# A decoder block in one kernel: constants on two queues and a split of the biases at the front, the shared gate product ahead of the last routed tile, and a new order on ScalarE and VectorE within a step

**Trace summary.** The page is one execution under the profiler, slowest core; times in us unless marked ns, Lnnn a source line. Parts: engine busy times, 40 slices in busy tenths (PEclk is TensorE's granted clock), DMA queues, the critical chain, the costliest instruction groups (busy, mean ns, idle before and its releaser), DMA issues.

```text
span 1439.6 us, 32777 instructions
## 1 busy us (share of the span) xinstructions
PE 1329.7 (92%) x10494; PEld 1121.9 (78%) x10495; DVE 866.5 (60%) x2243; ACT 621.0 (43%) x1103; POOL 569.5 (40%) x826
## 2 busy tenths in 40 slices
PE   2699999999999986799999999999999997999995
PEld 1477777777777775678888888888888886888884
DVE  3577777777777663445454545454454455676767
ACT  0466656665566552233333333333333333444443
POOL 0235656566656654312222222222222233434444
PEclk9799999999999996799999999999999999999998
DMA  7344554455554422423222222222222225555553
GB/s 196 110 139 142 172 170 162 155 175 168 158 160 140 128 75 87 141 49 75 64 68 64 68 64 68 64 68 64 68 64 68 64 76 169 176 166 165 173 158 125
DMA packets 200944, 167.99 MB, mean 117 GB/s; under 512 B 113869, under 2 KB 160723, under 8 KB 200851
## 3 DMA queue, kind: packets, MB, share of 16 engines
q1 hardware_dynamic: 179186, 122.87, 30.7%
q0 software_dynamic: 12960, 35.54, 7.1%
q10 hardware_dynamic: 8704, 8.39, 1.7%
HBM read 83.19 MB, written 64.91 MB: 103 GB/s over the span
## 4 chain that ended last, share of the span: by engine, by line
PE 68%; DVE 8%; POOL 7%; issue 7%; ACT 4%; DMA 3%; SPq 1%; POOLq 0%; ACTq 0%; DVEq 0%
PE ps L1126 36%; PE ps L1183 13%; PE ps L1144 5%; POOL expert_rows L493 3%; PE ps L1013 3%; PE ps L1015 2%; PE ps L1017 2%; DMA expert_rows<-area,posr 2%; DVE area L760 2%; POOL nrm L474 1%; POOL area L507 1%; PE ps L1049 1%; DVE area L857 1%; PE ps L1085 1%; ACT wall L553 1%
## 5 line engine op out<-in xcount | busy, mean ns | idle before, releaser
L1126 PE MATMUL ps<-area,wall 128*128 128x256 f16 x4944 | 566.4, 275 | 18.8 <-DMA area<-x_cols 7.2
L1126 PEld LDWEIGHTS ps<-area,wall 128*128 (+1 forms) x4944 | 485.1, 99 | 84.2 <-issue 17.0
L941 DVE SCALAR_TENSOR_TENSOR area<-area,ps 128x1024 f32<-128x1024 f32 x71 | 86.7, 1221 | 196.4 <-ACT area L662 185.3
L1183 PE MATMUL ps<-wall,area 128*128 x1704 | 197.8, 273 | 4.1 <-issue 2.8
L1183 PEld LDWEIGHTS ps<-wall,area 128*128 128x128 f16 x1704 | 165.2, 98 | 27.8 <-issue 8.7
L530 POOL DMA_INDIRECT expert_out<-area,dest x142 | 139.2, 980 | 80.9 <-POOL dest L525 50.0
L654 ACT CAST area<-area 128x1024 f16<-128x1024 f32 x71 | 74.2, 1045 | 207.6 <-DVE area L935 207.6
L525 POOL TENSOR_TENSOR dest<-second,area 128x2 uint32<-128x2 uint32 x71 | 14.2, 199 | 369.2 <-ACT area L658 333.0
L493 POOL DMA_INDIRECT expert_rows<-area,posr x128 | 128.5, 1004 | 32.5 <-issue 32.5
L938 DVE TENSOR_TENSOR area<-area 128x1024 f16<-128x1024 f32 x71 | 87.0, 1226 | 80.1 <-ACT area L654 80.1
L662 ACT ACTIVATE area<-ps 128x1024 f32<-128x1024 f32 x71 | 72.7, 1024 | 140.9 <-PE ps L1126 140.9
(11 more groups left out here) (155 smaller groups left out, 1979.4 us busy)
## 6 DMA issues: line engine op xcount, KB each, us to landing
area<-expert_out SPq DMA_DIRECT2D x64, 256.0 KB, 4.0
area<-in_wunits SPq DMA_DIRECT2D x54, 256.0 KB, 3.6
area<-in_xT SPq DMA_DIRECT2D x32, 256.0 KB, 2.6
area<-in_x SPq DMA_DIRECT2D x32, 256.0 KB, 2.8
area<-in_cT SPq DMA_DIRECT2D x32, 256.0 KB, 3.3
area<-in_ctxt SPq DMA_DIRECT2D x32, 256.0 KB, 3.0
x_rows<-area SPq DMA_DIRECT2D x32, 256.0 KB
x_cols<-area SPq DMA_DIRECT2D x32, 256.0 KB, 3.2
```

The source lines that it names most:

```text
L941: v.scalar_tensor_tensor(out=tthg, in0=tthg, scalar=1.0, in1=g_ps, op0=ALU.add, op1=ALU.mult).then_inc(thg_s, 1)
L1126: last = mm(acc_ps[:, hch * TR:(hch + 1) * TR], wunit(e, w * DC + ch, pw, hch * P, (hch + 1) * P), xT[:, at:at + TR], start=ch == 0 and k ...
L1183: last = mm(ty_ps[:, h, :], thT[c.slot(2)][:, pa, at:at + P], wdown(ec, hch, pw), start=hch == 0 and k == 0, stop=hch == HC - 1 and k == 2)
```

**Old kernel.**

| | us |
|---|---|
| median of 3 runs | 1441.73 (1440.65 to 1441.78) |
| profiled execution | 1441.73 |
| its span | 1439.6 |

**Computes.**

```python
def _L0_attn_ref(x, B_w, C_w, gate_w, gate_b, log_decay):
    Bu_proj = einsum('bls,ds->bld', einsum('bld,sd->bls', x, B_w), C_w)
    h = exclusive_scan(sigmoid(log_decay), Bu_proj)        # along the 128 rows
    return sigmoid(x @ gate_w.T + gate_b) * h
def _L0_xattn_ref(encoder_hc, decoder_hq, w_sim, b_sim, W_qv, b_qv):
    Sim = hc @ w1 [rows] + hq @ w2 [columns] + (hc * w3) @ hq.T + b_sim
    hq_hat = softmax(Sim, 2) @ hq
    hc_bar = softmax(max(Sim, 2), 1) @ hc
    return concat([hc, hq_hat, hc * hq_hat, hc * hc_bar]) @ W_qv + b_qv
def _L0_ffn_ref(x, router_w, experts_bias, w1, w3, w2, sw1, sw3, sw2):
    shared_out = (silu(x @ sw1) * (x @ sw3)) @ sw2
    top 2 of 8 experts by x @ router_w.T + experts_bias, softmax of the two as weights
    return weighted sum over the two experts of (silu(x @ w1) * (x @ w3)) @ w2  + shared_out
x = _layernorm(x + _L0_attn_ref(x, ...))
x = _layernorm(x + _L0_xattn_ref(x, ctx_1024, ...))
x = _layernorm(x + _L0_ffn_ref(x, ...))
```

**Modification.** At the front, the constants are issued in a new order, the second set from two queues (SyncE's and ScalarE's); the biases are split on one partition by ScalarE and GpSimd, and each part is moved to its row by a DMA; the powers of the decay are transposed after the first product; VectorE's other constants are worked out in step 1; the eight stores of padding rows go to steps 8 to 15; the first two weight units are cast after the first tanh. In a step, ScalarE copies `x2T` first and projects the query ahead of the second normalization, and VectorE multiplies by `apow` ahead of the row sums. At the end, TensorE does the shared gate product of pair 4 ahead of the last tile's down product; summing a pair lags one step behind where it was, VectorE takes the shared pair's products ahead of it, three steps take a second pair, one more column block is loaded ahead, and VectorE subtracts the last low part in GpSimd's place. The diff, cut to its core:

```diff
-        NK1, NK2 = 7, 13
+        K1 = [(decay[:, 0, :], log_decay), (bias_in[:, 0:D], gate_b), (bias_in[:, D:2 * D], b_qv), (ident[:, :], c_ident),
+              (Bw_sb, Bw), (CwT_sb, CwT), (gm[:, :, 0:D], gwT.rearrange("(c p) n -> p c n", p=P))]
+        K2 = [(tri[:, :], c_tri), (wsim_sb[:, :, :], w_sim), (bsim_sb[:, :], b_sim.partition_broadcast(P)),
+              (w1row, w_sim1.partition_broadcast(P)), (Wqv_sb, W_qv.rearrange("(c p) n -> p c n", p=P)),
...
+        NK1, NK2 = len(K1), len(K2)
...
+        LAST = NP - FILL
+        EXTRA = (6, 12, 18)
+
+        def ready(t):
+
+            return max(t - 1, 0) + sum(k < t for k in EXTRA)
+
+        def summed(t):
+            if t == LAST:
+                return range(ready(t), NP)
+            return range(ready(t), ready(t + 1))
+
...
-            sp.dma_start(ident[:, :], c_ident).then_inc(k1_in, 16)
+            for dst, src in K1:
+                sp.dma_start(dst, src).then_inc(k1_in, 16)
             load_xT(0)
...
+            for dst, src in K2[:5]:
                 sp.dma_start(dst, src).then_inc(k2_in, 16)
...
+            for u in range(2):
+                sp.dma_start(stage[u], wunits[u]).then_inc(w_in[u], 16)
...
-            sp.wait_ge(pad_s, 2)
-            for i in range(E):
-                sp.dma_start(xs[E * REGION + i * TR:E * REGION + (i + 1) * TR, :].rearrange("(h p) d -> p h d", h=2), padrow[:, :, :]) \
...
-            for u in range(2):
-                sp.dma_start(stage[u], wunits[u]).then_inc(w_in[u], 16)
...
+                if SPARE <= i < SPARE + E:
+                    sp.wait_ge(pad_s, 2)
+                    n = E * REGION + (i - SPARE) * TR
+                    sp.dma_start(xs[n:n + TR, :].rearrange("(h p) d -> p h d", h=2), padrow[:, :, :]).then_inc(spare_out, 16)
...
+            for t in range(LAST + 1):
+                if t + FILL + 3 < NP:
+                    load_cx(t + FILL + 3)
+                for m in ([0] if t == 0 else [k + 1 for k in summed(t)]):
...
+            for k in range(2):
+                pool.wait_ge(part_s, k + 1)
+                g.tensor_tensor(bias_in, bias_in, bias_part[k], ALU.subtract).then_inc(rest_s, 1)
...
+            for t in range(LAST + 1):
+                f = t + FILL
+                for n, k in enumerate(summed(t)):
+                    if n == 1 and t < LAST:
+                        c_lo(f)
                     norm_pool(pool, mv1, mv3_s, nrm1, ve3_s, rs3_s, mr3_s, nb3_s, out_s, k)
...
+                if f < NP - 1 and len(summed(t)) < 2:
+                    c_lo(f)
...
+            for dst, src in K2[5:]:
+                act.dma_start(dst, src).then_inc(k2_in, 16)
...
-            act.wait_ge(k2_in, 16 * NK2)
...
+            for k in range(3):
+                wait(act, rest_s, k)
+                s_.copy(bias_part[k], bias_in).then_inc(part_s, 1)
+                if k < 2:
+                    act.wait_ge(set_mm, k + 1)
+                    s_.copy(gm[:, k, D:2 * D], gm_ps[k]).then_inc(gm_s, 1)
+                act.wait_ge(part_s, k + 1)
+                act.dma_start(bias_b[k:k + 1, :, :].rearrange("p a d -> p (a d)"), bias_part[k]).then_inc(bias_in_s, 16)
...
-                if i >= 0:
+                if real(d):
+                    act.wait_ge(x2T_mm, d + 1)
...
+                    s_.copy(x2T[d % 2], x2T_ps).then_inc(x2T_s, 1)
+                if i >= 1:
                     for u in range(2 * i, min(2 * i + 2, UNITS)):
                         unit_hi(u)
                 if real(a):
                     act.wait_ge(gate_mm, a + 1)
...
+                if i == 0:
+                    act.wait_ge(k2_in, 16 * NK2)
+                    s_.activation(rw_hl[:, 0, :, :], rwT_sb[:, :, :], ACT.Copy, scale=WSCALE).then_inc(rw_s, 1)
+                    unit_hi(0)
+                    unit_hi(1)
...
-                if real(c):
-                    act.wait_ge(nb2_s, c + 1)
...
                 if real(a):
                     wait(act, sim_mm, a)
                     wait(act, pc_mm, a)
@@ -621,6 +641,17 @@
                         last = s_.activation(qT[:, ch * D:(ch + 1) * D], x1T_ps[:, ch * D:(ch + 1) * D], ACT.Identity,
                                              bias=wsim_sb[:, 1, ch:ch + 1], scale=wsim_sb[:, 2, ch:ch + 1])
                     last.then_inc(qT_s, 1)
+                if real(c):
+                    act.wait_ge(nb2_s, c + 1)
...
+                    s_.copy(xrow[c % 4][:, :, 0:D].bitcast(F16)[:, :, 0:D], two(x2[c % 2])).then_inc(xhi_s, 1)
...
+            for t in range(LAST):
+                f = t + FILL
+                c_tanh(f)
+                for k in summed(t)[:1]:
+                    result(k)
+                c_hi(f)
+                if t:
                     c_y(f - 1)
-                if k < NP:
-                    act.wait_ge(out_s, k + 1)
-                    act.dma_start(out[2 * k:2 * k + 2, :, :].rearrange("s l d -> l s d"), two(normed[k % 2])) \
-                        .then_inc(out_done[k % 2], 16)
+                for k in summed(t)[:1]:
+                    store(k)
+                for k in summed(t)[1:]:
+                    result(k)
+                    store(k)
+            c_y(NP - 1)
+            for k in summed(LAST):
+                result(k)
+                store(k)
...
-            steps = 0
-
-            def bias_link(ins):
...
-            bias_link(v.memset(sum3, 0.0))
-            for k in range(3):
-                bias_link(v.tensor_copy(hg3, bias_in))
-                bias_link(v.tensor_tensor(bias_in, bias_in, hg3, ALU.subtract))
-                bias_link(v.scalar_tensor_tensor(out=sum3, in0=hg3, scalar=third[:, k:k + 1], in1=sum3, op0=ALU.mult, op1=ALU.add))
-            bias_link(v.tensor_copy(keep, sum3))
...
+            dve.wait_ge(set_mm, 3)
...
+            def constants():
+                dve.wait_ge(k2_in, 16 * NK2)
+                v.tensor_copy(ident_h[:, :], ident[:, :])
...
+                v.memset(padrow[:, :, D + 1:D + 2], float(E)).then_inc(pad_s, 1)
+                dve.wait_ge(pad_s, 2)
+                dve.wait_ge(wplus_s, 2)
...
-                if real(b):
-                    dve.wait_ge(x1_s, b + 1)
-                    for s in range(2):
-                        v.scalar_tensor_tensor(out=two(prod)[:, s, :], in0=two(x1[b % 2])[:, s, :], scalar=1.0, in1=w1row,
-                                               op0=ALU.mult, op1=ALU.mult, accum_out=scol[:, s:s + 1]).then_inc(dot_s, 1)
+                if i == 1:
+                    constants()
                 if real(a):
                     dve.wait_ge(bp_mm, a + 1)
                     wait(dve, cum_mm, a)
                     v.tensor_tensor(two(bpw), bp_ps, apow.unsqueeze(1).to_broadcast([P, 2, D]), ALU.mult).then_inc(bpw_s, 1)
+                if real(b):
+                    dve.wait_ge(x1_s, b + 1)
...
+            for t in range(LAST):
+                f, ks = t + FILL, summed(t)
+                for k in ks[:1]:
+                    sums(k)
+                c_stt1(f)
+                for k in ks[:1]:
+                    rows(k + 1)
+                c_stt2(f)
+                if t == 0:
                     rows(0)
-                if k < NP:
-                    dve.wait_ge(acc2_s, 2 * k + 2)
-                    dve.wait_ge(ysh_s, k + 1)
-                    v.tensor_tensor(acc[k % 2], ysh[k % len(ysh)], acc[k % 2], ALU.add).then_inc(acc3_s, 1)
-                    dve.wait_ge(acc3_s, k + 1)
-                    wait(dve, nb3_s, k)
-                    stats(two(acc[k % 2]), bn1, bn3_s, mv1, mv3_s, k)
-                if f < NP:
-                    c_stt1(f)
-                if m < NP:
-                    rows(m)
-                if f < NP:
-                    c_stt2(f)
+                for k in ks[1:]:
+                    sums(k)
+                    rows(k + 1)
+            dve.wait_ge(chi_s, NP)
+            v.tensor_tensor(chT[(NP - 1) % 2][:, 1, :], ch32, chT[(NP - 1) % 2][:, 0, :], ALU.subtract).then_inc(clo_s, 1)
+            for k in summed(LAST):
+                sums(k)
+                if k + 1 < NP:
+                    rows(k + 1)
...
-            pe.wait_ge(dk_s, 3 + 2 * 6)
-            for ch in range(DC):
-                last = tr(apow_ps[:, ch * P:(ch + 1) * P], apowT[:, ch, :], ident[:, :])
-            last.then_inc(set_mm, 1)
             for ch in range(DC):
                 mm(gm_ps[ch], Bw_sb[:, ch * P:(ch + 1) * P], CwT_sb, start=True, stop=True).then_inc(set_mm, 1)
-            pe.wait_ge(pool_k, 4)
-            pe.wait_ge(bias_s, 11)
-            pe.wait_ge(pow_s, 1)
             pe.wait_ge(gm_s, 2)
...
                     if a == 0:
-                        bias(bank(2), 0)
-                    for s in range(2):
+                        pe.wait_ge(dk_s, 3 + 2 * 6)
                         for ch in range(DC):
-                            last = mm(gate_ps[:, s, :], part(xT_sb[a % 2], ch, s), gm[:, ch, 0:D], start=False, stop=s == 1 and ch == DC - 1)
```

(155 more changed lines are left out.)

74 lines of the change are left out of this document (14 added, 60 removed).

**Outcome.** Faster: a run takes 2.3% less time than it did.

| | before | after |
|---|---|---|
| median, us (4 runs each, same chip) | 1441.76 (1440.65 to 1441.90) | 1407.32 (1406.38 to 1410.15) |
| ratio | | 0.9766, 95% interval 0.9749 to 0.9783 |
| span of the profiled execution | 1439.6 | 1404.8 |

The kernel is 34 us faster; the prediction was 1402 us with a range of 1391 to 1416. The total hides how differently the parts came out. The next table takes the start of the same piece of TensorE's work in both traces; the last column is what the stretch before that mark gave.

A forecast was written before the change was run, and what follows sets the result against it. TensorE was taken to bound the kernel almost everywhere, the change acting where it doesn't: front 17 + steps 7 + after the routed tiles 10 + end 6 = 40 us, 1441.7 - 40 = 1402 us, range 1391 to 1416.

The forecast's parts named there:

- The loss that the forecast feared: Steps: normalization behind the projection delays TensorE's next bias product 2 us in each of 32 steps, about 1473 us; slower 0.02.
- The steps give 7 us: Steps, 60 to 540 us: new orders cut TensorE's waits of 9.5 us (apow) and 4.9 (x2T); part moves, 7 us counted.
- The front gives 17 us: Kernel start: constants landed near 12 us, first tanh near 16 instead of 38.15; moved VectorE work returns 1.5; net 17 us.
- The turn after the tiles gives 10 us: After the routed tiles: reordering removes TensorE's waits of 7.0 us for L896 and 3.1 us for L541, 10 us.
- Three pairs moved into earlier steps cost nothing: Shared-pair steps: three results move into earlier steps, where GpSimd and VectorE have room; no cost counted.
- The end gives 6 us: After the last product: two instead of four results remain, but its own chain ends last, so 6 us, not 7.
- the 3.5 us that the forecast gave to a left-over result: End: each result left over costs about 3.5 us of a serial norm chain.

**Why the prediction was right in total and wrong in its parts.**

The time, 1407.3 us, lay in the range of 1391 to 1416 and 5 us above the forecast of 1402. That is partly luck: a gain 19 us larger than forecast in the steps met gains that were smaller than forecast, and a loss, elsewhere, which add to 24. The shares of the front, the turn and the end are differences of the same mark in two traces; runs isolate only the steps and the doubled steps.

**The main cause: the three new orders inside a step.** The kernel before with these orders alone, and nothing else of the change, took 1416.3 us against 1442.7, so they give 26 of the 34 us. With them alone TensorE needed 434.8 us from the product of step 2 to that of step 31, in the changed kernel 434.5, in the kernel before 460.6. TensorE bounds the steps; in the trace of before it idled, in most of them, 0.3 to 1.4 us at one or two of three places, where its next operand stood in another engine's list behind something that nobody was waiting for. With the orders it doesn't wait at all from step 3 to 31, and a pair of steps takes 30.00 us instead of 31.69. The loss that the forecast feared, 2 us in each step because the normalization stands behind the projection, didn't come.

**"The steps give 7 us": this is the step that failed.** The forecast listed two waits, 9.5 us for the product by `apow` and 4.9 for the copy of x2T, left the third (3.7 us for the query projection) out of the sum, and then halved the rest on the guess that waits move elsewhere. That failed in three ways.
- A wait costs more than its idle time. In a kernel with two of the three orders, a pair of steps with one wait of 0.28 us took 30.57 us against 30.00 without: 0.57. In the trace of before a pair with 1.11 us of idle took 31.69: 1.69. So about 0.3 us come on top of each wait. 14 + 12 + 5 waits with 18.1 us of idle and 0.3 us each on top give 27 us; 26 were measured.
- Waits did move, but only to places that the same change also cured. With VectorE's order alone the waits for x2T rose from 12 to 22 and the gain was 10.7 us; with x2T's copy alone 6.8 us; with both together TensorE waited 12 times instead of 5 for the query projection, and the gain was 14.5 us. The third order, which was priced at nothing, brought 10 to 12 us more.
- The halving had no row behind it. The change serves all three places at once, so nothing was left for the waits to move to.

**"The front gives 17 us": right in kind, 13 measured.** The mechanism held: first product at 11.54 us instead of 24.68, gating at 25.10 instead of 38.74. Mis-sized was the tanh, forecast at 16 us and seen at 23.10. Each bias part now travels 1 KB by DMA, which took 5.5 us beside 369 GB/s of loads, and TensorE stood still for 2.61 us until about the time that the third landed. After that stop the gate product ran at half the later pace: 2.05 us for 4 products, where 8 of the same take 1.89 us in a late step, although the record has the granted clock at 1.00 (2.4 GHz) in this stretch. What made them slow was not settled.

**"The turn after the tiles gives 10 us": 6.6 measured, and 3.1 of the 10 don't belong there.** The forecast added two waits of TensorE, 7.0 us for VectorE's gate product (L896) and 3.1 us for GpSimd's subtraction (L541), "behind a norm". The timeline of the kernel before has the second one 218 us later, ahead of the last down product. GpSimd was idle for 4.25 us before L541, until ScalarE's cast was done: no norm held it back.

```profile
1206.28 7.46 PE L1126 MATMUL ps<-area,wall 128*128 128x256 f16 x48 [7.01 <-DVE area L896]
...
1421.67 2.12 POOL L541 TENSOR_TENSOR area<-area 128x1024 f16<-128x1024 f32 x1 [4.25 <-ACT area L633]
...
1423.85 2.79 PE L1144 MATMUL ps<-wall,area 128*128 128x256 f16 x24 [3.12 <-POOL area L541]
```

In the kernel after, the same two places have these lines:

```profile
1168.79 5.42 PE L1166 MATMUL ps<-area,wall 128*128 128x256 f16 x48 [3.48 <-DVE area L923]
...
1392.15 4.46 PE L1190 MATMUL ps<-wall,area 128*128 128x256 f16 x24 [4.98 <-DVE area L1008]
```

So neither place is free of waits: 7.01 us became 3.48, and 3.12 became 4.98. In the turn TensorE idled 9.0 us in three waits before, and 4.3 us after; and the 48 matmuls behind the longest wait took 7.46 us before (granted clock 0.72 from 1206 to 1214 us, a mean between the two levels) and 5.42 us after (granted clock 1.00). These two differences make up the 6.6 us; that they come near the 7.0 of the forecast is luck. The 3.48 us are for VectorE's gate product of pair 5, which stands behind the first rows and the first sum; those have to wait for the last scattered rows. VectorE stood idle for 5.61 us until these had landed (1164.07), while ScalarE's tanh for the gate product was done at 1161.13. The wait went one pair later instead of vanishing. No run isolates it.

**"Three pairs moved into earlier steps cost nothing": wrong, 12.5 us lost.** VectorE and GpSimd had room by busy time, and the forecast stopped there. Two prices show in the trace. In a doubled step ScalarE has a second result to write, the tanh of the next step stands behind it and VectorE's gate product behind the tanh: the first two doubled steps cost TensorE 2.4 us each (9.55 and 8.54 us for two steps of 7.86). And each doubled step shortens the distance between the pair that is summed and the pair that is multiplied. After the third, at step 18, the sum needs an output that ScalarE copies only at the end of the step before, the loop closes over VectorE and ScalarE, and every step takes 8.72 us instead of 7.86. Of these 8.72 us the sum takes 2.15, as it now starts beside a GpSimd subtraction, where it took 0.68 in all steps before. With the third doubled step moved to 26 the steps returned to 7.86 and the kernel took 1400.7 us, its ratio 0.9705 instead of 0.9766. Without doubled steps all 12.5 us came back.

**"The end gives 6 us", and 3.1 more that the forecast had put in the turn: 0.6 measured.** Two results fewer are left over, but between the start of the last shared pair and the end of the span 26.3 us pass against 26.9. VectorE's gate product of that pair starts 7.4 us after the pair's start instead of 3.9, as the late sum of the short loop stands ahead of it; this eats 3.5 us. VectorE does the last subtraction in GpSimd's place, and from the start of that gate product to the last down product 6.3 us pass instead of 7.3: about 1 us of the 3.1. The last down product also took 4.46 us against 2.79: the granted clock from 1392 to 1397 us is 0.66, a mean between the two levels of 1.2 and 2.4 GHz, against 1.00 in the kernel before. Without the doubled steps the end took 32.7 us, 6.4 more, so the 3.5 us that the forecast gave to a left-over result are borne out for results that aren't hidden: the new list of ScalarE puts the copy of the last product ahead of them.

**What to carry to other kernels.**

Where one engine bounds a pipelined step, list every wait it has in a step, count its idle time plus what a wait adds beyond that (0.3 us here, for TensorE), and look at what stands ahead of the awaited instruction in the other engine's list. If nobody waits for what stands ahead, swap them, and do it for all such places together, as waits move between them. Before work is pulled into earlier steps of a software pipeline, free busy time isn't the question: write down how many steps lie between producer and consumer, when in the step the producer runs, and what the consumer will overlap with when it runs there. Look up where in time a wait of a table stands before it goes into a sum. And a list that is drained at the end should take what is ready before what has to be waited for.

**What the runs showed of the hardware that I had not expected.**

- VectorE's sum of two SBUF operands (128 x 512, FP32) takes 0.68 us alone and up to 2.15 us when it starts beside GpSimd's cast-and-subtract of 2.12 us: it started at 1382.71, GpSimd ran from 1382.19 to 1384.31, and the sum ended at 1384.86. That fits standing still until GpSimd is done rather than sharing, to within 0.13 us of the 0.68 that it takes alone. In the kernel without doubled steps all 32 sums take 0.68 to 0.69 us. The Trainium skill, "SBUF — State Buffer", section "SBUF: two separate sides", states that a VectorE operation with two SBUF inputs and a GpSimd operation that reads SBUF take an exclusive lock on a shared port pair and the second blocks until the first has ended; the trace agrees. The same stretched a row sum in the steps from 0.41 to 1.37 us.
- A DMA of 1 KB from a second issuing queue took 5.5 us while the first queue's loads filled the DMA engines at 369 GB/s; loads of 0.5 and 4 KB from the same queue, issued before 1.7 us while the DMA engines were nearly idle, took 2.1 and 1.9 us.
- TensorE's clock didn't follow the length of the stop just before. The last down product ran at 2.79 us after an idle time of 3.12 us in the kernel before, but at 4.46 us (granted clock 0.66) after 4.98 us in the changed kernel and at 4.47 us (granted clock 0.66) after only 2.19 us in the kernel without doubled steps.
